# An image filter in three interleaved pairs, with one of its products on GpSimd, beside a text encoder

## The chip, the cores and the metric

One core of a Trainium2 chip runs the whole program in one launch. The metric is the device time of that launch in microseconds, from the first to the last instruction of the core and the little that lies around it. Lower is better.

## The reference, cut to what matters

Eight images of 256 x 256 are filtered, eight texts of 128 tokens pass a four-layer encoder, and both are put together (384 rows of 256) and pass one block with windowed attention and a spiking feed-forward part. The filter is what the change is about. For each image:

```python
u = sigmoid(o / EPS)
q = zeros_like(o)
for _ in range(MAXITER):                     # 10
    u_nabla = _conv(u, nabla_w)              # two differences, down and to the right
    q = q - TAU * (u_nabla[0] * vf1 + u_nabla[1] * vf0)
    q = maximum(q, 0.0)
    Tq = _conv(stack([vf1 * q, vf0 * q]), div_w)   # two differences, up and to the left
    u = sigmoid((o - Tq) / EPS)
return (o - Tq) / EPS
```

The text encoder is the ordinary one: attention with 16 heads of 16, a projection, layer norm, a feed-forward part of 1024 with relu, layer norm. The fused block: layer norm, attention of 8 heads over a window of 64 with a sink, layer norm, 256 to 1024, relu and square, 1024 to 256, and five steps of a spiking neuron, counted.

## The kernel before

**Tiles.** The filter works on two images at a time (a pair): 64 partitions for each image, four rows of 256 in each partition, 1024 elements per partition and operation. One iteration is twelve operations of VectorE over 1024 elements, all float32: columns_apart and rows_apart (the two differences of u, into fb and fa), columns_weighed and rows_weighed (times the field vf), advance_columns and advance_rows (into the state q), flux_rows and flux_cols (into p1 and p0), divergence_columns and divergence_rows (differences of these), divergence_both and divergence_out. Then filter_out on ScalarE takes the tanh for the next u (1024 elements). Twice in an iteration the border row between partitions has to be fetched by a DMA that SyncE issues: rows_below after the tanh (needed by rows_apart) and rows_above after flux_rows (needed by divergence_rows). The four pairs are filtered one after the other, ten iterations each, 40 in all; iteration it belongs to pair it // 10, and each needs the tanh of the one before.

**Text.** There are 16 blocks (4 layers x 4 pairs of texts). block_step(a, f) runs attention of block a beside the feed-forward part of block f = a - 1. On TensorE: carry_attn and project_out of f (the attention's output, with its residual), scores and values of a, turn_ffn, the eight ff1/ff2 groups of f, turn_probs and attend of a, then keys and queries of a + 1. On ScalarE: exps (one instruction and one accumulator read for each head), copies out of PSUM, norm_attn, norm_ffn. On VectorE: head_max (a minimum over PSUM, 128 x 1024), moments_attn, shift_attn, moments_ffn, reciprocals, normalise. On GpSimd: scale_attn, scale_ffn (small powers) and carry_bias (hT_r, 128 x 512). hold_clock issues transposes of the identity whose result nobody uses.

**Fusion.** fuse_first (text number 0, with the feed-forward part of the last block), fuse_step for 1 to 4, fuse_late for 5 and 6, fuse_end for 7, and fuse_last. Here hid_f takes the place of o_all, and the filter has ended by fusion 4.

**Order.** Each engine runs a list written out by hand, one function for each step and engine; the filter's operations are put between the text's in VectorE's list. BLOCK_ITERS and FUSE_ITERS say how many iterations a step holds: two in each of the 16 text steps, and 2, 1, 2, 1, 2 in fusions 0 to 4. SyncE has one queue for all loads, stores and border rows, in the order of the steps. Engines meet by semaphores alone. In the profile a line is that of the helper: L1718 is columns_apart, L1724 columns_weighed, L1731 rows_apart, L1759 flux_rows, L1775 divergence_rows, L1784 divergence_out, L1789 head_max, L1802 moments, L1822 shift_attn, L644 project_out, L539 turn_ffn or turn_attn, L658 ff1, L561 carry, L481 hT_r, L1091 and L1085 the tanh, L1104 exps, L1167 queries_out.

## Time and profile before

| | |
|---|---|
| median of 3 runs | 990.42 us (987.7 to 991.5) |
| the profiled execution's own time | 990.68 us |
| its span | 988.9 us |
| busy: TensorE, VectorE, ScalarE, GpSimd | 91%, 84%, 71%, 12% of the span |
| granted TensorE clock, mean | 0.975 |

The page gives busy time by engine, then the costliest groups of instructions. A timeline has one line for each instruction, or for several alike in a row (x8): its start, its length, the engine and line, what it writes and reads, and in brackets the idle time of the engine just before it and what ended it. The table by stretch has the busy time of each engine in a chosen stretch, the clock that TensorE was granted there (1.00 is 2.4 GHz, 0.50 is 1.2 GHz) and the DMA's share and rate.

### The profile page before, as it was taken

What the parts mean: (1) busy time and instruction counts of PE and PEld (TensorE: products, weight loads), DVE (VectorE), ACT (ScalarE), POOL (GpSimd) and SP (SyncE); (2) the same over time, 40 slices, a digit from 0 to 9 for tenths busy, and PEclk for the clock granted to TensorE, in tenths of its full rate; (3) what the DMA queues carried; (4) which work ended last, traced back from release to release, by engine and by line L of the source; (5) the groups of instructions that cost most, each with busy time, mean ns of one, the idle gap of its engine ahead of it and who ended that gap; (6) DMA issues with size and microseconds to landing.
All of it is one profiled execution on the core that took longest, in us unless ns stands there. A gap on an engine that the chain in (4) does not pass through costs nothing.

```text
span 988.9 us, 18677 instructions
## 1 busy us (share of the span) xinstructions
PE 900.7 (91%) x6860; PEld 689.1 (70%) x6860; DVE 833.7 (84%) x1160; ACT 700.3 (71%) x2252; POOL 119.5 (12%) x147
## 2 busy tenths in 40 slices
PE   6599999999999999999999997989998998999997
PEld 5377767777777777777777775767675766767675
DVE  5989999999999999999999998887799599442543
ACT  2776877887877787887786775657767686766842
POOL 5201111101101101101101111001011111000000
PEclk8699999999999999999999999799999999999999
DMA  5312120121010211010220010000001000100000
GB/s 155 113 39 80 30 96 16 58 92 43 17 48 11 71 59 36 14 48 20 66 77 17 12 38 11 12 22 12 28 17 38 17 22 11 49 27 2 18 1 32
DMA packets 24923, 38.98 MB, mean 39 GB/s; under 512 B 4000, under 2 KB 20608, under 8 KB 23552
## 3 DMA queue, kind: packets, MB, share of 16 engines
q1 hardware_dynamic: 24448, 36.74, 11.7%
q0 software_dynamic: 384, 1.05, 0.5%
q8 instruction: 55, 0.90, 0.4%
q14 instruction: 36, 0.29, 0.1%
HBM read 22.21 MB, written 5.24 MB: 28 GB/s over the span
## 4 chain that ended last, share of the span: by engine, by line
DVE 47%; PE 24%; ACT 18%; issue 8%; DMA 2%; POOL 1%; SPq 0%; DVEq 0%; POOLq 0%; ACTq 0%
ACT prob L1104 8%; PE ps_t L865 6%; DVE f L1753 4%; DVE neg_max L1789 4%; PE ps_m L876 4%; DVE f L1780 4%; DVE f L1784 4%; DVE p L1765 4%; DVE f L1775 4%; ACT u L1091 3%; DVE f L1770 3%; DVE f L1718 2%; DVE f L1737 2%; DVE f L1748 2%; DVE f L1724 2%
## 5 line engine op out<-in xcount | busy, mean ns | idle before, releaser
L1104 ACT ACTIVATE prob<-ps_s,neg_max 128x128 f32<-128x128 f32 x512 | 181.7, 407 | 4.2 <-DVE neg_max L1789 4.2
L1104 ACT ACTIVATION_READ_ACCUMULATOR prob<-ps_s,neg_max 128x1 f32 x512 | 126.4, 248 | 0.0
L669 PE MATMUL ps_t<-w,hidT 128*128 128x256 f32 x512 | 125.7, 383 | 0.0
L1112 ACT ACTIVATE probT<-ps_t 128x512 f32<-128x512 f32 x128 | 80.8, 631 | 45.1 <-PE ps_t L615 29.8
L669 PEld LDWEIGHTS ps_t<-w,hidT 128*128 128x128 f32 x512 | 91.0, 190 | 12.1 <-issue 2.8
L615 PE MATMUL ps_t<-ident,prob 128*128 128x128 f32 x512 | 82.7, 286 | 13.0 <-ACT probT L1112 8.1
L865 PE MATMUL ps_t<-km,w_fc 128*128 128x384 f32 x256 | 91.5, 492 | 1.4 <-ACT km L1302 1.4
L615 PEld LDWEIGHTS ps_t<-ident,prob 128*128 128x128 f32 x512 | 59.9, 145 | 40.1 <-ACT prob L1104 19.8
L1789 DVE TENSOR_REDUCE neg_max<-ps_s 128x8 f32<-128x1024 f32 x64 | 77.4, 1212 | 1.2 <-PE ps_s L605 1.2
L1361 ACT ACTIVATE prob<-ps_s,neg_max 128x128 f32<-128x128 f32 x192 | 54.1, 376 | 26.1 <-DVE neg_max L1970 25.7
L658 PE MATMUL ps_t<-hT_f,w 128*128 128x256 f32 x256 | 65.2, 399 | 3.3 <-ACT hT_f L1116 3.3
L554 PE MATMUL ps_s<-hT_a,w_attn 128*128 128x256 f32 x256 | 67.2, 399 | 0.8 <-ACT hT_a L1131 0.8
L865 PEld LDWEIGHTS ps_t<-km,w_fc 128*128 128x128 f32 x256 | 46.2, 190 | 26.1 <-ACT km L1302 1.9
L876 PE MATMUL ps_m<-w_pr,o_all 128*128 128x256 f32 x256 | 63.8, 385 | 0.0
L658 PE MATMUL ps_y<-hT_f,w 128*128 128x256 f32 x256 | 60.6, 379 | 0.0
L1091 ACT ACTIVATE u<-f 128x1024 f32<-128x1024 f32 x36 | 38.1, 1059 | 30.4 <-DVE f L1784 30.4
L658 PEld LDWEIGHTS ps_t<-hT_f,w 128*128 128x128 f32 x256 | 49.5, 199 | 13.2 <-ACT hT_f L1116 6.6
L1718 DVE TENSOR_TENSOR f<-u 128x1024 f32<-128x1024 f32 x40 | 48.9, 1224 | 11.3 <-ACT u L1091 9.9
L1146 ACT ACTIVATE h<-ps_y,shift_a,rstd_a 128x256 f32<-128x256 f32 x32 | 16.4, 563 | 53.2 <-DVE shift_a L1822 53.2
L554 PEld LDWEIGHTS ps_s<-hT_a,w_attn 128*128 128x128 f32 x256 | 46.9, 198 | 9.1 <-issue 3.0
L1731 DVE TENSOR_TENSOR f<-u 128x1024 f32<-128x1024 f32 x40 | 48.9, 1222 | 4.3 <-DMA u<-u 4.0
L1780 DVE TENSOR_TENSOR f<-f 128x1024 f32<-128x1024 f32 x40 | 48.9, 1222 | 3.7 <-issue 0.3
(179 smaller groups left out, 2007.4 us busy)
## 6 DMA issues: line engine op xcount, KB each, us to landing
w<-in_w SPq DMA_DIRECT2D x8, 1024.0 KB, 5.0
u<-u SPq DMA_DIRECT2D x80, 63.0 KB
p<-p SPq DMA_DIRECT2D x80, 63.0 KB
w_attn<-in_w_attn SPq DMA_DIRECT2D x4, 768.0 KB, 4.7
out<-w SPq DMA_DIRECT2D x7, 384.0 KB, 2.6
o_all<-in_o SPq DMA_DIRECT2D x4, 512.0 KB, 4.2
filtered<-f_out SPq DMA_DIRECT2D x4, 512.0 KB, 2.8
x<-filtered SPq DMA_DIRECT2D x8, 256.0 KB, 2.8
```

Of the source, the lines that this page charges most:

```text
L554: last = mm(dst, w_attn[:, c, D * w + P * m:D * w + P * m + P], hT_a[:, k % 2, c], start=(c == 0), stop=(c == KC - 1))
L615: last = tr(ps_t[:, 1, P * hh:P * hh + P], prob[:, n % 2, 4 * half + hh], ident[:])
L658: last = mm(ff_banks[j % 2][:, D * (m % 2):D * (m % 2) + D], w1[:, c, P * m:P * m + P], hT_f[:, c], start=(c == 0), stop=(c == KC - 1))
L669: last = mm(ps_t[:, 0, D * t:D * t + D], hidT[:, m, P * t:P * t + P], w2[:, m], start=False, stop=(m == MC - 1), skip_group_check=True)
L865: last = mm(ps_t[:, m % 2, 0:TOK], w_fc[:, c, P * m:P * m + P], xn2T[:, c], start=(c == 0), stop=(c == KC - 1))
L876: last = mm(dst, hid_f[:, m, P * t:P * t + P], w_pr[:, m], start=(m == 0), stop=(m == MC - 1))
L1091: A(u[:, 0:RPP, 0:IMG], fa, ACT.Tanh, scale=0.25).then_inc(s["act_tanh"], 1)
L1104: last = A(prob[:, n % 2, hh], ps_s[n % 2][:, hh], ACT.Exp, scale=-1.0, bias=neg_max[:, n % 2, hh:hh + 1], accum_out=den)
L1112: A(probT[:, 4 * half:4 * half + 4].rearrange("p h k -> p (h k)"), ps_t[:, 1], ACT.Copy).then_inc(s["act_pT"], 1)
L1718: tt(fb, u[:, 0:RPP, 1:], u[:, 0:RPP, 0:IMG], ALU.subtract).then_inc(s["u_cols"], 1)
L1780: tt(fa, fa, fb, ALU.add).then_inc(s["div_rc"], 1)
L1789: dve.tensor_reduce(neg_max[:, n % 2], ps_s[n % 2][:], AX.X, ALU.min).then_inc(s["dve_max"], 1)
```

## The change

Three pairs are now in work at once: iteration j belongs to pair j % 3 in its round j // 3, for 30 iterations, all in the text's steps; the fourth pair has its ten in the fusion steps. Each of the three has its own u and q (u_ring, q_ring; two of them lie in qz and xn2, which the fusion needs only later), while fa, fb, p0 and p1 are shared. divergence_out writes into the pair's u, and the tanh works in place. The text's steps hold 1, fourteen times 2, and 1 iterations, the fusion steps 2 each. In text steps 1 to 14 the product columns_weighed of the first iteration is computed by GpSimd (weigh_columns), ahead of scale_attn in its queue; in step 0, the last step and the second iterations VectorE does it. The last text step has lists of its own (seam_step). In the first step the weights and images 1 and 2 are issued by SyncE behind the first rows_above, images 1 ahead of the weights and images 2 behind them, and first_tanh of pairs 1 and 2 stand in ScalarE's list. The lists of all steps are set anew; below are those of a text step on VectorE, and what moves on TensorE and ScalarE is told after the diff.

```diff
-BLOCK_ITERS = [2, 2, 2, 2, 2, 2, 2, 2, 2, 2, 2, 2, 2, 2, 2, 2]
+BLOCK_ITERS = [1, 2, 2, 2, 2, 2, 2, 2, 2, 2, 2, 2, 2, 2, 2, 1]
-FUSE_ITERS = [2, 1, 2, 1, 2, 0, 0, 0]
+FUSE_ITERS = [2, 2, 2, 2, 2, 0, 0, 0]
+RING = PAIRS - 1
+def pair_of(j):
+    return j % RING if j < TEXT_ITERS else RING
...
+        u_ring = [in_rows(u_own[:]), in_rows(qz[:].rearrange("p a c n -> p (a c n)")), in_rows(u_third[:])]
...
 # GpSimd
+            def weigh_columns(it):
+                pool.wait_ge(s["u_cols"], it + 1)
+                pool.tensor_tensor(fb, fb, vf[:, 1], ALU.mult).then_inc(s["u_cols_v"], 1)
...
+            def block_step(k, it):
+                weigh_columns(it)
                 scale_attn(k)
                 carry_bias(k)
+                scale_ffn(k)
...
 # SyncE, each text step
                 for i in range(its):
+                    if it + i + 1 < TEXT_ITERS and k:
+                        rows_below(it + i + 1)
                     rows_above(it + i)
                     if k == 0:
-                        (first_weights if i == 0 else first_ff_out)()
+                        load_images(1)
+                        first_weights()
+                        first_ff_out()
+                        load_images(2)
+                        rows_below(it + i + 1)
...
 # VectorE
             def columns_apart(it):
+                u = u_ring[ring_of(it)]
                 dve.wait_ge(s["act_tanh"], it + 1)
+                if it:
+                    dve.wait_ge(s["div_rc"], it)
...
             def divergence_out(it):
                 dve.wait_ge(s["div_rc"], it + 1)
-                stt(fa, o_all[:, it // ITERS], 4.0, fa, ALU.mult, ALU.subtract).then_inc(s["dve_div"], 1)
+                stt(u_ring[ring_of(it)][:, 0:RPP, 0:IMG], o_all[:, pair_of(it)], 4.0, fa, ALU.mult, ALU.subtract).then_inc(s["dve_div"], 1)
...
+            def block_step(a, f, it):
                 columns_apart(it)
+                rows_apart(it)
                 moments_attn(f)
                 head_max(a, 0)
+                head_max(a, 1)
+                shift_attn(f)
+                advance_columns(it)
+                rows_weighed(it)
+                advance_rows(it)
+                flux_rows(it)
+                flux_cols(it)
+                divergence_columns(it)
+                divergence_rows(it)
+                divergence_both(it)
+                divergence_out(it)
+                columns_apart(it + 1)
+                head_max(a, 2)
+                columns_weighed(it + 1)
+                rows_apart(it + 1)
+                advance_columns(it + 1)
+                rows_weighed(it + 1)
+                head_max(a, 3)
+                advance_rows(it + 1)
+                reciprocals(a, 0)
+                flux_rows(it + 1)
+                flux_cols(it + 1)
+                moments_ffn(f)
+                divergence_columns(it + 1)
+                divergence_rows(it + 1)
+                reciprocals(a, 1)
+                normalise(a, 0)
+                divergence_both(it + 1)
+                normalise(a, 1)
...
+                divergence_out(it + 1)
+                restart()
```

On TensorE a text step now has turn_ffn behind turn_probs(a, 0, 0), attend(a, 1) ahead of carry_ffn, and at its end ff2's last group, turn_attn(a + 1), attend(a, 2), turn_probs(a, 3, 0), turn_rden(a, 0), keys(a + 1, 0), turn_probs(a, 3, 1), keys(a + 1, 1), attend(a, 3), turn_rden(a, 1), queries(a + 1). On ScalarE exps(a, 0, 0) stand ahead of norm_attn, then probs_out(a, 0, 0) and ffn_in; values_out comes behind exps(a, 1, 1), filter_out(it) ahead of hidden_out(f, 3), and filter_out(it + 1) is the step's last. In the first step positions_first leads VectorE's list, and filter_out(0) stands ahead of queries_out(1) on ScalarE. In the last text step x_out(0), fuse_keys and the rest of fusion 0's start are spread between the step's own calls, with one iteration. In fuse_first the list of VectorE begins with six filter operations (columns_apart, columns_weighed, advance_columns, rows_apart, rows_weighed, advance_rows) ahead of moments_attn; before there were three. In the fusion steps calls trade places with neighbours on all three engines.

## Rows read from the trace of the kernel before

**Rows 1.** busy time (us), share of the span and instructions, from the page
```profile
PE 900.7 (91%) x6860; PEld 689.1 (70%) x6860; DVE 833.7 (84%) x1160; ACT 700.3 (71%) x2252; POOL 119.5 (12%) x147
```

**Rows 2.** by stretch: length, busy us of PE, PEld, DVE, ACT, POOL, clock, DMA, GB/s
```profile
0.00:54.40 54.40, 34.70 (x220) 26.46 (x221) 39.02 (x57) 26.80 (x95) 19.94 (x35) 0.78 0.47 134
...
308.85:345.40 36.55, 34.06 (x254) 26.70 (x253) 35.63 (x44) 28.18 (x103) 4.58 (x5) 1.00 0.16 51
...
565.55:608.95 43.40, 38.33 (x273) 30.14 (x271) 42.08 (x64) 30.04 (x103) 6.52 (x7) 0.96 0.07 25
608.95:660.20 51.25, 42.69 (x358) 33.63 (x356) 43.81 (x74) 28.72 (x72) 5.15 (x9) 0.90 0.04 11
660.20:702.95 42.75, 42.16 (x346) 31.04 (x347) 29.01 (x53) 31.16 (x77) 3.97 (x4) 0.96 0.07 22
702.95:746.50 43.55, 41.14 (x346) 30.02 (x346) 41.03 (x64) 31.28 (x78) 5.72 (x4) 1.00 0.06 19
746.50:792.55 46.05, 42.62 (x347) 30.88 (x347) 35.05 (x60) 32.03 (x79) 3.96 (x4) 0.96 0.09 30
792.55:836.10 43.55, 41.13 (x346) 30.02 (x347) 41.33 (x65) 31.28 (x78) 5.72 (x4) 1.00 0.06 19
...
617.00:629.00 12.00, 10.20 (x85) 8.23 (x86) 10.84 (x16) 7.75 (x23) 1.27 (x1) 0.58 0.04 12
```

**Rows 3.** timeline (start, us, engine, line, operation, idle before), VectorE, front of step 8
```profile
309.98 1.23 DVE L1718 TENSOR_TENSOR f<-u 128x1024 f32<-128x1024 f32 x1 [0.39 <-ACT u L1091]
311.24 1.23 DVE L1724 TENSOR_TENSOR f<-f,vf 128x1024 f32<-128x1024 f32 x1
312.38 0.75 DVE L1802 BATCH_NORM_STATS2 stats_a<-ps_y 128x6 f32<-128x256 f32 x2
...
313.33 1.19 DVE L1789 TENSOR_REDUCE neg_max<-ps_s 128x8 f32<-128x1024 f32 x1
314.57 0.16 DVE L1822 SCALAR_TENSOR_TENSOR shift_a<-mv_a,rstd_a 128x2 f32<-128x2 f32 x1
```

**Rows 4.** timeline, TensorE, same step
```profile
309.58 1.99 PE L644 MATMUL ps_y<-w_attn,attnT 128*128 128x256 f32 x8 [0.15 <-DVE attnT L1798]
...
315.84 0.66 PE L539 MATMUL ps_y<-ident,h 128*128 128x128 f32 x4 [1.27 <-ACT h L1146]
...
318.15 1.99 PE L658 MATMUL ps_t<-hT_f,w 128*128 128x256 f32 x8 [0.25 <-ACT hT_f L1116]
...
329.21 0.66 PE L561 MATMUL ps_t<-ident,hT_r 128*128 128x128 f32 x4 [0.60 <-POOL hT_r L481]
```

**Rows 5.** one group of the page, ScalarE's exps (busy us, mean ns)
```profile
L1104 ACT ACTIVATE prob<-ps_s,neg_max 128x128 f32<-128x128 f32 x512 | 181.7, 407 | 4.2 <-DVE neg_max L1789 4.2
```

**Rows 6.** timeline, GpSimd at 26 us and in step 8
```profile
26.51 0.29 POOL L450 TENSOR_SCALAR_AFFINE_SELECT mask<-mask 64x128 bf16<-64x128 bf16 x1
26.94 1.08 POOL L449 TENSOR_SCALAR_AFFINE_SELECT mask<-mask 64x128 bf16<-64x128 bf16 x1
...
328.11 1.04 POOL L481 TENSOR_TENSOR hT_r<-hT_f,cols 128x512 f32<-128x512 f32 x1 [13.65 <-DVE f L1784]
```

**Rows 7.** timeline, VectorE in the first step
```profile
26.58 1.29 DVE L1775 TENSOR_TENSOR f<-p 128x1024 f32<-128x1024 f32 x1
...
42.92 1.18 DVE L1759 SCALAR_TENSOR_TENSOR p<-f,vf 128x1024 f32<-128x1024 f32 x1
...
47.16 1.22 DVE L1775 TENSOR_TENSOR f<-p 128x1024 f32<-128x1024 f32 x1 [0.67 <-DMA p<-p]
```

**Rows 8.** the table by stretch, two microseconds in which weights are loaded
```profile
48.00:50.00 2.00, 2.00 (x24) 1.37 (x22) 1.86 (x3) 1.06 (x3) 0.00 (x0) 0.80 0.98 414
```

**Rows 9.** timeline, ScalarE, end of the first step
```profile
54.61 0.60 ACT L1167 ACTIVATE qT<-ps_s 128x512 f32<-128x512 f32 x1 [0.20 <-PE ps_s L554]
```

**Rows 10.** timeline, VectorE, fusion 0
```profile
610.82 1.23 DVE L1731 TENSOR_TENSOR f<-u 128x1024 f32<-128x1024 f32 x1 [2.56 <-DMA u<-u]
```

**Rows 11.** timeline, TensorE, fusion 0
```profile
617.35 0.66 PE L822 MATMUL ps_s<-ident,prob 128*128 128x128 f32 x4 [3.07 <-ACT prob L1361]
```

More of the change, by code:

```diff
@@ L687, in block_step @@
                 turn_probs(a, 0, 0)
+                turn_ffn(f)
                 ff1(f, 0)
@@ L1856, in block_step @@
                 head_max(a, 2)
[L1857 to L1860 removed]
+                reciprocals(a, 0)
                 head_max(a, 3)
[L1862 to L1869 removed]
@@ L1870, in block_step @@
-                reciprocals(a, 0)
-                if its > 1:
-                    advance_rows(it + 1)
+                copy_text_first()
+                moments_x(0)
+                norm_x_first()
+                normalise(a, 0)
+                scale_biases()
                 reciprocals(a, 1)
-                if its > 1:
-                    flux_rows(it + 1)
-                    flux_cols(it + 1)
                 moments_ffn(f)
-                if its > 1:
-                    divergence_columns(it + 1)
-                    divergence_rows(it + 1)
-                    divergence_both(it + 1)
@@ L1905, in first_step @@
                 advance_rows(0)
-                flux_rows(0)
-                flux_cols(0)
-                divergence_columns(0)
-                head_max(0, 0)
-                head_max(0, 1)
-                divergence_rows(0)
-                divergence_both(0)
-                divergence_out(0)
                 positions_rest()
-                columns_apart(1)
-                columns_weighed(1)
-                rows_apart(1)
-                advance_columns(1)
+                reciprocals(0, 0)
@@ L2097, in fuse_step @@
[L2097 to L2109 removed]
+                tile_max(n, 2, 1)
@@ L2110, in fuse_step @@
+                columns_apart(it + 1)
+                tile_normalise(n, 1)
+                columns_weighed(it + 1)
+                rows_apart(it + 1)
+                advance_columns(it + 1)
+                tile_normalise(n, 2)
+                rows_weighed(it + 1)
+                shift_tokens(n + 1)
+                advance_rows(it + 1)
+                flux_cols(it + 1)
+                flux_rows(it + 1)
                 residual(n)
```

681 lines of the change are left out of this document (358 added, 323 removed).

## The prediction, made blind

> **What bounds the kernel now.** I read the page's busy times first [rows 1]: TensorE is busy for 91% of the span and VectorE for 84%, so the shares alone do not say which of them sets the end. The table by stage does [rows 2]. The reader is to compare, in each stage, the length with the two busy times. A text step (steps 2 to 12 of the 15 are alike) takes 36.55 us, VectorE works 35.63 of them and TensorE 34.06: VectorE is the bound, and TensorE, with 2.5 us idle, is close behind. In the fusion steps behind 660 us TensorE leads. The spans of the profiled execution are 988.9 us and its own time is 990.68; I count changes of the span and add them to 990.68, which stands 0.26 above the median of the runs shown, 990.42.
>
> The timelines of one text step [rows 3, 4] show how the two engines hang together. VectorE's queue has no gap but 0.39 us, in which the first difference of the step waits for ScalarE's tanh. An operation of 1024 elements takes 1.22 us, but the next starts 1.14 us after it if it does not need its result and 1.26 us after it if it does (311.24 to 312.38, 309.98 to 311.24). TensorE waits 1.27 us for the normalised rows (ScalarE, behind shift_a), 0.25 us for hT_f and 0.60 us for GpSimd's hT_r, the last because hT_r waits for divergence_out.
>
> **The change part by part.**
> Text steps 1 to 14, VectorE. One of 24 filter operations leaves its queue (columns_weighed of the first iteration): 1.14 us. The wait for the tanh goes, since the next iteration belongs to another pair: 0.39 us. Differences of columns and rows now stand beside each other, so that about five operations start 0.12 us sooner: 0.6 us. Against that, flux_rows no longer has head_max behind it. In the first step flux_rows starts at 42.92 and divergence_rows, held by the border rows that come by DMA, at 47.16: 4.24 us [rows 7]. The new first iteration puts flux_cols and divergence_columns between them, 1.14 + 1.26 + 1.14 = 3.54 us: 0.70 us of new wait. VectorE's floor is 36.55 - 1.14 - 0.39 - 0.6 + 0.7 = 35.1 us.
>
> GpSimd's product. The trace has no product of this size there. hT_r, half as many elements, takes 1.04 us [rows 6]; twice that is 2.1 us, and with a fixed part less, so 1.9 to 2.1. The second question is when it gets at its data. The same affine_select takes 0.29 us and, once VectorE has begun an operation with two operands in SBUF (L1775, 26.58 to 27.87), 1.08 us: it ends at 28.02, just behind it [rows 6, 7]. So I let the product begin when rows_apart, which VectorE starts right behind columns_apart, is over: 2.3 us after the step's first difference, done at 4.4. VectorE meanwhile reads PSUM (moments, two head_max) and has its next use of fb, advance_columns, at 1.14 + 1.14 + 0.95 + 2 x 1.2 + 0.1 = 5.7 us. The product is therefore hidden, with 1.3 us to spare. Behind it on GpSimd stands scale_attn, with shift_attn, norm_attn and turn_ffn waiting. From the end of moments to shift_a, which waits for that pair of operations, there are 1.2 us now (313.4 to 314.57) [rows 3]; begun at 4.4 the pair ends at about 5.5, and shift_attn is due at 5.6, because head_max(a, 1) stands ahead of it. Cost 0 to 0.3 us.
> The Trainium skill, "SBUF — State Buffer", section "Who interferes with whom", says that of a VectorE operation with two SBUF inputs and a GpSimd operation that reads SBUF the one issued first holds the shared port for its whole length. The rows show that with GpSimd as the loser; the opposite order, which would speak against this change, is a rival below.
>
> Text steps, TensorE. Its calls stay the same. From the start of project_out to the first ff1 there are 8.57 us now (309.58 to 318.15) [rows 4]. In the new order, from project_out's start: moments at 2.1, head_max(a, 0) to 4.3, the exps of four heads (0.41 us each, a little overlapped, so 1.5) to 5.8 [rows 5], norm_attn to 6.8, turn_ffn to 7.5, probs_out and ffn_in to 8.7; rows_apart, now ahead of moments, can add 0.3. So 8.7 to 9.0: nothing is gained here, for what head_max and exps gain by being early, norm_attn loses by coming behind them. From that ff1 to the next project_out it is now 36.55 - 8.57 = 27.98 us, of which 0.60 (hT_r), 0.15 and some 0.5 of short waits are idle: 26.7 of work. hT_r comes sooner, since divergence_out ends about 17.4 us after project_out's start and carry_ffn now also has attend ahead of it: its wait goes. What is late next is head_max(a, 3), moved behind four filter operations: it ends at 25.3, the exps behind it at 28.1, when TensorE reaches turn_attn at 28.2. The tie costs some 0.2 us. So the step is 8.9 + 26.7 + 0.2 = **35.8 us**, 0.75 less than now. The bounds are VectorE's floor of 35.1 and 36.5, if the short waits stay. For 14 steps: **-10.5 us** (-20 to -1).
>
> First step (54.4 us). One iteration instead of two. The exps of the second row half wait for head_max behind the first iteration today; in the new order they begin about 3.5 us sooner. But the SP queue issues weights and images 1 and 2 (3.3 MB) only behind flux_rows, at about 40 us, and first_tanh(2), which waits for image 2, stands ahead of queries_out(1) on ScalarE. The window at 48 us moved 414 GB/s [rows 8]; 3.3 MB are 8 us, plus 2 of latency, plus 3.5 of issues before the last: image 2 lands at 51 to 53. Two tanh and queries_out later it is 53 to 55, against 54.61 + 0.60 now [rows 9]. The gain shrinks to **-2 us** (-5 to +2).
>
> Seam (565.55 to 608.95, 43.4 us) [rows 2]. One iteration fewer takes some 12 operations, 14 us, from VectorE's 42.08; TensorE's 38.33 then decide, with waits. The 43.4 contain a front of about 10.6 us and a rest of 32; the front falls by 1.7 (no tanh of a new pair), the rest by about 1.5 as norm_x_first and normalise come sooner: **-3 us** (-4.5 to 0).
>
> Fusion 0 (51.25 us). VectorE's first operation waits 2.56 us for border rows of an image whose tanh came last in the step before, ahead of moments_attn; TensorE waits 3.07 us at 617.35 behind it [rows 10, 11], and from 617 to 629 has a granted clock of 0.58, mostly the level of 1.2 GHz [rows 2]. In the new order that border is ready one step ahead. Six filter operations (6.9 us) then lie ahead of moments_attn, beside fuse_queries, project_out and tile_scores (7.3 us): moments come some 1.3 us earlier. If the clock then holds, up to 5 us more are saved. I take half: **-4 us** (-8 to 0).
>
> Fusion 1 to 4. Steps with one iteration and two are not told apart by VectorE but by the clock: 42.75 (one), 43.55 (two), 46.05 (one; granted clock 0.96), 43.55 (two) [rows 2]. With two everywhere at 43.5: +0.75 and -2.55, **-2 us** (-4 to +3). The late steps only change orders: **-0.5** (-3 to +2).
>
> Sum: -10.5 - 2 - 3 - 4 - 2 - 0.5 = -22, so 990.7 - 22 = **968.5 us**.
>
> **The rivals.**
> (a) TensorE is the bound and keeps its waits: the product on GpSimd frees VectorE for nothing. For it: TensorE's front does not shrink. Against: the 0.60 us of hT_r have a visible cause that goes. Text steps 36.3: -3.5 instead of -10.5, seams as above: 975.5 us.
> (b) VectorE's floor decides, and TensorE's waits close with it: text steps 35.0, -21.5, total about 957.5 us. For it: 35.63 of 36.55 busy now. Against: the chain of 8.7 us and the exps behind head_max(a, 3).
> (c) GpSimd holds what VectorE's rows_apart needs. The place is rows_apart, right behind columns_apart, in 14 steps; it decides if GpSimd's product begins ahead of rows_apart. Price: it then waits the product out, about 2.1 us, and moments, head_max and the whole chain behind it too: 35.8 + 2.1 = 37.9, 14 x 2.1 = 29 us: 998 us, slower. Against it: a successor on VectorE starts 0.08 us before its forerunner ends [rows 3], ahead of any signal to GpSimd. The page named above gives the rule by which this would happen.
> (d) TensorE's clock. The text steps have it in full with waits of 1.27 and 0.25 us at the front; the waits that go before a fall are of the size of 3.07 us. New waits of about 0.2, 0.5 and 1.1 us at the front might bring it down once per step, at some 1.7 us, what fusion 3 loses with a granted clock of 0.96 over 46.05 us [rows 2]: 24 us, no change, 992 us.
>
> **How the numbers follow.** Forecast 0.62, (a) 0.14, (b) 0.12, (c) 0.07, (d) 0.05. The range takes in (a) and (b) and the bounds of seams and first step on either side: 950 to 986; (c) and (d) lie outside. About 0.5% (5 us) is what a measurement of this kernel can tell from no change. Faster by more: 0.86, from the forecast, (a) and (b), less their upper ends; within it: 0.07; slower: 0.07.
>
> **What would show it.** In the new profile: steps from carry to carry of 35.8 us; the product at 1.9 to 2.1 us, starting as rows_apart ends; no wait of advance_columns for GpSimd; divergence_rows of the first iteration waiting 0.7 us for its border; no wait of TensorE for hT_r; in fusion 0 no wait of rows_apart for a DMA. Product times over 2.5 us, rows_apart over 1.3 us, or a granted clock below 1.00 in the text steps would make the prediction wrong; so would image 2 landing after 55 us.

## The result and the profile after

The changed kernel takes 980.61 us (median of 4 runs, 978.6 to 981.55), the one before 990.96 us beside it (987.7 to 994.61): ratio 0.989, 95% interval 0.986 to 0.992. It is faster by 10.4 us where 22 were forecast, so less than half of the gain came; 980.61 lies inside the range of 950 to 986. The profiled execution has a span of 979.8 us, against 988.9, with a mean granted clock of 0.977 against 0.975.

The page's busy times, and the table by stretch (length, then busy us of PE, PEld, DVE, ACT, POOL, then clock, DMA share, GB/s) for step 0, step 1, a steady step (9), step 14 and the last; then fusions 0 to 4; then seven microseconds of step 14. They answer to [rows 1, 2].

```profile
PE 897.0 (92%) x6860; PEld 688.2 (70%) x6860; DVE 815.7 (83%) x1146; ACT 704.7 (72%) x2252; POOL 165.5 (17%) x165
```

```profile
0.00:51.44 51.44, 32.31 (x221) 24.97 (x222) 24.47 (x45) 25.72 (x94) 18.92 (x39) 0.83 0.47 140
51.44:90.08 38.64, 34.64 (x254) 27.95 (x253) 34.77 (x42) 27.57 (x99) 7.81 (x6) 0.96 0.21 71
340.97:376.58 35.61, 33.57 (x253) 26.84 (x252) 34.24 (x42) 28.60 (x103) 8.62 (x6) 1.00 0.09 31
519.43:559.05 39.62, 36.21 (x254) 28.88 (x253) 35.94 (x45) 28.83 (x102) 8.62 (x6) 0.91 0.07 24
559.05:599.78 40.73, 38.45 (x273) 29.73 (x271) 31.62 (x53) 29.00 (x103) 3.88 (x7) 0.96 0.14 46
599.78:644.25 44.47, 37.86 (x358) 30.18 (x357) 40.30 (x71) 29.35 (x74) 4.92 (x9) 1.00 0.04 10
644.25:687.87 43.62, 43.05 (x347) 30.99 (x347) 39.49 (x62) 29.60 (x75) 3.17 (x4) 0.96 0.06 19
687.87:734.10 46.23, 42.63 (x346) 29.59 (x347) 44.75 (x68) 32.17 (x79) 3.17 (x4) 1.00 0.08 26
734.10:779.82 45.72, 43.38 (x347) 30.71 (x347) 44.75 (x68) 32.19 (x79) 3.17 (x4) 0.96 0.09 27
779.82:825.48 45.66, 42.46 (x346) 29.57 (x347) 44.72 (x68) 32.18 (x79) 3.17 (x4) 1.00 0.09 27
528.00:535.50 7.50, 6.13 (x20) 4.79 (x20) 6.74 (x7) 4.92 (x21) 0.00 (x0) 0.54 0.06 18
```

Stage by stage, before to after, with the forecast's term behind it:

| stage | before | after | change | forecast |
|---|---|---|---|---|
| step 0 | 54.4 | 51.4 | -3.0 | -2 |
| steps 1 to 14 | 511.1 | 507.6 | -3.5 | -10.5 |
| seam | 43.4 | 40.7 | -2.7 | -3 |
| fusion 0 | 51.25 | 44.5 | -6.8 | -4 |
| fusions 1 to 4 | 175.9 | 181.2 | +5.3 | -2 |
| late steps and end | 152.8 | 154.3 | +1.5 | -0.5 |

The sum is -9.2, the difference of the spans -9.1. Two terms carry the miss: fusions 1 to 4 by 7.3 us and the text steps by 7. Some stages differ between executions without any edit in them: step 0 took 51.1 to 53.1 us in the traces of the runs below that leave it alone, and the last stretch 28.9 or 30.6 us, with or without a fall of the clock.

The steady text step came out close to its forecast of 35.8: 35.6. Its front, on VectorE, GpSimd and TensorE (timelines: start, length, operation, idle time before it), answers to [rows 3, 4, 6]:

```profile
341.40 1.22 DVE L1823 TENSOR_TENSOR f<-u_third 128x1024 f32<-128x1024 f32 x1
342.54 1.22 DVE L1837 TENSOR_TENSOR f<-u_third 128x1024 f32<-128x1024 f32 x1
343.67 0.76 DVE L1910 BATCH_NORM_STATS2 stats_a<-ps_y 128x6 f32<-128x256 f32 x2
...
344.63 2.32 DVE L1897 TENSOR_REDUCE neg_max<-ps_s 128x8 f32<-128x1024 f32 x2
347.00 0.16 DVE L1930 SCALAR_TENSOR_TENSOR shift_a<-mv_a,rstd_a 128x2 f32<-128x2 f32 x1
```

```profile
342.70 3.27 POOL L522 TENSOR_TENSOR f<-f,vf 128x1024 f32<-128x1024 f32 x1 [4.21 <-DVE f L1823]
345.93 0.19 POOL L499 TENSOR_TENSOR var_eps_a<-mv_a,eps_c 128x2 f32<-128x2 f32 x1
...
359.04 1.86 POOL L518 TENSOR_TENSOR hT_r<-hT_f,cols 128x512 f32<-128x512 f32 x1 [12.15 <-DVE u_third L1892]
```

```profile
341.41 1.89 PE L693 MATMUL ps_y<-w_attn,attnT 128*128 128x256 f32 x8
...
350.10 1.56 PE L707 MATMUL ps_t<-hT_f,w 128*128 128x256 f32 x6 [1.11 <-ACT hT_f L1199]
```

VectorE's rows_apart (L1837, 342.54) has begun when the product on GpSimd (L522) starts at 342.70, and keeps its 1.22 us; the product ends at 345.97, 2.2 us behind the end of rows_apart at 343.76. shift_a follows at 347.00, at once behind head_max. TensorE's ff1 starts 8.69 us behind project_out (8.7 forecast). hT_r takes 1.86 us instead of 1.04, beside the next columns_apart, and TensorE no longer waits for it in this step.

### The profile page after: what moved, and what is told of

It is laid out like the page before. It is cut to its first block, busy times and chain, and to the rows that moved or that the text cites. A ratio compares the mean times of both kernels' runs of the same rounds, so it can differ in the third digit from the quotient of the medians.

```text
span 979.8 us, 18722 instructions
## 1 busy us (share of the span) xinstructions
PE 897.0 (92%) x6860; PEld 688.2 (70%) x6860; DVE 815.7 (83%) x1146; ACT 704.7 (72%) x2252; POOL 165.5 (17%) x165
## 4 chain that ended last, share of the span: by engine, by line
DVE 41%; PE 32%; issue 10%; ACT 9%; DMA 5%; SPq 2%; POOL 0%; DVEq 0%; another core or an unknown queue 0%; POOLq 0%; ACTq 0%
PE ps_t L941 5%; DVE neg_max L1897 5%; ACT prob L1187 4%; DVE f L1837 4%; DMA p<-p 3%; PE ps_s L603 3%; PE ps_t L664 3%; PE ps_t L718 3%; DVE p L1867 3%; PE ps_m L952 3%; DVE f L1823 2%; DVE f L1843 2%; DVE f L1888 2%; PE ps_t L707 2%; DVE f L1883 2%
## 5 line engine op out<-in xcount | busy, mean ns | idle before, releaser
L1187 ACT ACTIVATION_READ_ACCUMULATOR prob<-ps_s,neg_max 128x1 f32 x512 | 120.1, 235 | 0.0
L718 PE MATMUL ps_t<-w,hidT 128*128 128x256 f32 x512 | 118.9, 379 | 0.0
L718 PEld LDWEIGHTS ps_t<-w,hidT 128*128 128x128 f32 x512 | 93.5, 190 | 10.7
L707 PE MATMUL ps_t<-hT_f,w 128*128 128x256 f32 x256 | 68.2, 412 | 17.3 <-ACT hT_f L1199 17.3
L603 PE MATMUL ps_s<-hT_a,w_attn 128*128 128x256 f32 x256 | 65.1, 390 | 0.8 <-ACT hT_a L1214 0.8
L518 POOL TENSOR_TENSOR hT_r<-hT_f,cols 128x512 f32<-128x512 f32 x16 | 28.2, 1762 | 193.3 <-DVE u_third L1892 63.3
L1883 DVE TENSOR_TENSOR f<-p 128x1024 f32<-128x1024 f32 x40 | 48.9, 1223 | 13.0 <-DMA p<-p 12.9
L522 POOL TENSOR_TENSOR f<-f,vf 128x1024 f32<-128x1024 f32 x14 | 44.8, 3200 | 76.8 <-DVE f L1823 76.8
L2080 DVE TENSOR_REDUCE rmax<-ps_s 128x4 f32<-128x512 f32 x48 | 32.8, 683 | 23.9 <-PE ps_s L888 23.9
L952 PEld LDWEIGHTS ps_m<-w_pr,o_all 128*128 128x128 f32 x256 | 45.5, 190 | 7.2 <-issue 1.1
```

The lines of the kernel that those rows point to most:

```text
L522: pool.tensor_tensor(fb, fb, vf[:, 1], ALU.mult).then_inc(s["u_cols_v"], 1)
L603: last = mm(dst, w_attn[:, c, D * w + P * m:D * w + P * m + P], hT_a[:, k % 2, c], start=(c == 0), stop=(c == KC - 1))
L707: last = mm(ff_banks[j % 2][:, D * (m % 2):D * (m % 2) + D], w1[:, c, P * m:P * m + P], hT_f[:, c], start=(c == 0), stop=(c == KC - 1))
L718: last = mm(ps_t[:, 0, D * t:D * t + D], hidT[:, m, P * t:P * t + P], w2[:, m], start=False, stop=(m == MC - 1), skip_group_check=True)
L952: last = mm(dst, hid_f[:, m, P * t:P * t + P], w_pr[:, m], start=(m == 0), stop=(m == MC - 1))
L1187: last = A(prob[:, n % 2, hh], ps_s[n % 2][:, hh], ACT.Exp, scale=-1.0, bias=neg_max[:, n % 2, hh:hh + 1], accum_out=den)
```

## The experiments

All stages named are of the profiled executions; a time of the whole is the median. "After" is 980.6 us.

### The product back on VectorE

```diff
 # VectorE, block_step
                 rows_apart(it)
+                columns_weighed(it)
 # GpSimd, block_step
-                weigh_columns(it)
```

> The changed kernel with GpSimd's product given back to VectorE, behind rows_apart, in text steps 1 to 14; nothing else. Theory (the text step is held by the chain moments, head_max, exps, layer norm, ff1 on one side and by VectorE's queue of 34.3 us busy on the other, both near 35.6 us): the product ahead of moments delays both by 1.14 us, so text steps of 36.7 to 36.8 us instead of 35.62 and about 995 us in all (+14 to +16). Rival 1 (TensorE alone is the bound, the product's place is worth nothing): text steps stay within 0.2 us of 35.62, 980.6 us in all. Rival 2 (GpSimd's product harms more than it gives, by making rows_apart or scale_attn late): text steps get shorter, under 35.5 us.

Measured 1003.03 us (1001.8 to 1005.07), 22 us more than after and 8 more than the theory said. Two of its steps in the table by stretch, the same work in both:

```profile
165.03:201.60 36.57, 33.56 (x254) 26.83 (x252) 35.22 (x43) 28.56 (x103) 5.40 (x5) 1.00 0.19 65
388.19:425.73 37.54, 34.80 (x253) 28.05 (x252) 35.31 (x43) 28.66 (x103) 5.39 (x5) 0.95 0.05 15
```

At full clock a step takes 36.57 us, 0.96 more than after and just what it took before the change [rows 2]. So in a steady step all of the gain is the product's place; three pairs in turn and the new order together pay nothing beyond it. But nine of the steps 3 to 13 were above 37.4 us, with a granted clock of 0.95 (0.91 in step 3): TensorE goes to 1.2 GHz for a stretch. That is rival (d)'s mechanism, and it costs 1 us a step here (2.2 in step 3).

Step 1 did not change: 38.62 us with no product on GpSimd, 38.64 with it.

```profile
51.09:89.71 38.62, 34.64 (x253) 27.94 (x252) 34.47 (x43) 27.45 (x99) 5.47 (x5) 0.96 0.22 73
```

```profile
53.88 1.23 DVE L1836 TENSOR_TENSOR f<-qz 128x1024 f32<-128x1024 f32 x1 [1.21 <-DMA qz<-qz]
```

### The same, with TensorE's wait filled

```diff
 # TensorE, block_step
                 turn_ffn(f)
+                pe_.wait_ge(s["act_pT"], 8 * a + 1)
+                for hh in range(8):
+                    tr(ps_t[:, 1, P * (hh % 4):P * (hh % 4) + P], ident[:], ident[:])
```

> The kernel of the first experiment (product back on VectorE, 1003.0 us) with eight more turns of the identity on TensorE behind turn_ffn in each text step, about 0.5 us of work laid into its wait for ScalarE's turned operand; their results are read by nobody. Theory (the falls of TensorE's clock in that experiment come with TensorE's short waits, so filling one of them keeps the clock): steps that took 37.5 us with one stretch at half clock take 36.6 again, total 993 to 997. Rival (the clock falls for another reason, or the turns delay ff1): steps stay at 37.5 or become 38, total 1003 to 1010.

Measured 992.74 us (988.96 to 995.05), 10.3 less. TensorE in one step without the turns, then with them, and that step's stretch:

```profile
396.68 0.66 PE L587 MATMUL ps_y<-ident,h 128*128 128x128 f32 x4 [0.26 <-ACT h L1228]
398.45 3.55 PE L706 MATMUL ps_t<-hT_f,w 128*128 128x256 f32 x8 [1.11 <-ACT hT_f L1198]
```

```profile
394.02 0.66 PE L587 MATMUL ps_y<-ident,h 128*128 128x128 f32 x4 [0.26 <-ACT h L1231]
394.52 1.09 PE L738 MATMUL ps_t<-ident 128*128 128x128 f32 x8
395.80 1.56 PE L706 MATMUL ps_t<-hT_f,w 128*128 128x256 f32 x6 [0.19 <-ACT hT_f L1201]
```

```profile
385.54:422.06 36.52, 34.47 (x261) 27.68 (x260) 35.22 (x43) 28.56 (x103) 5.39 (x5) 1.00 0.05 15
```

The wait of 1.11 us before ff1 becomes work (1.09 us of it, not the 0.5 expected), the clock holds in 9 of the steps 2 to 13 against 3 there, and ff1 starts no later, 10.26 us after the step's start in both. So the falls hang on TensorE's waits, not on the product as such. What the product on VectorE adds is the first of the three waits: 1.38 us where the changed kernel has 0.24.

### GpSimd first

```diff
 # VectorE, block_step
                 columns_apart(it)
-                rows_apart(it)
                 moments_attn(f)
+                rows_apart(it)
```

> The changed kernel with one pair of operations exchanged on VectorE in the text steps: moments_attn ahead of rows_apart, so that GpSimd's product starts while VectorE reads PSUM and rows_apart comes when it is running. Theory (whichever of the two starts first keeps the other out to its end, GpSimd as well as VectorE): the product takes 2.35 us instead of 3.27, rows_apart 2.5 to 2.8 us instead of 1.22, head_max starts about 1.5 us later in the step and the step takes 36.6 to 37.2 us: 995 to 1002 us in all. Rival (only GpSimd is ever held up; the 2.75 us of rows_apart in step 1 had to do with its late border rows): rows_apart stays at 1.22 us and the step within 0.3 us of 35.62, or shorter, because moments come 1.14 us sooner.

Measured 1011.11 us (1008.33 to 1012.12). One step, on VectorE and on GpSimd:

```profile
357.74 1.22 DVE L1823 TENSOR_TENSOR f<-u_third 128x1024 f32<-128x1024 f32 x1
359.68 0.76 DVE L1910 BATCH_NORM_STATS2 stats_a<-ps_y 128x6 f32<-128x256 f32 x2 [0.72 <-PE ps_y L693]
...
360.64 1.83 DVE L1837 TENSOR_TENSOR f<-u_third 128x1024 f32<-128x1024 f32 x1
```

```profile
359.03 2.35 POOL L522 TENSOR_TENSOR f<-f,vf 128x1024 f32<-128x1024 f32 x1 [4.20 <-DVE f L1823]
```

Undisturbed, the product takes 2.35 us, and rows_apart, begun 1.6 us after its start, takes 1.83 instead of 1.22: it ends 1.09 us behind the product (361.38), nearly as if it had begun where the product ended. That is rival (c)'s mechanism. Only 0.6 us of the 1.3 to 3.7 us that a step lost are the port; the rest are moments that wait 0.72 us for project_out, the later shift_a, and clock falls in 11 of the steps 1 to 13, which took 36.9 to 39.3 us.

### The shares of iterations, in the old kernel

```diff
-BLOCK_ITERS = [2, 2, 2, 2, 2, 2, 2, 2, 2, 2, 2, 2, 2, 2, 2, 2]
+BLOCK_ITERS = [2, 2, 2, 2, 2, 2, 2, 2, 2, 2, 2, 2, 2, 2, 1, 1]
-FUSE_ITERS = [2, 1, 2, 1, 2, 0, 0, 0]
+FUSE_ITERS = [2, 2, 2, 2, 2, 0, 0, 0]
```

> The kernel before, its pairs still one after the other and its orders untouched, with only the iterations dealt out as the changed kernel's fusion has them: 2 in text steps 0 to 13, 1 in steps 14 and 15, and 2, 2, 2, 2, 2 in fusions 0 to 4. Theory (a fusion step with two iterations holds VectorE for about 44.8 us; the 43.55 us that such a step took before was so short because its last operations ran in the step behind it, which had one iteration): fusions 2 to 4 take 45.5 to 46 us each, fusions 1 to 4 together 180 to 183 us instead of 175.9. Rival (what made them long in the changed kernel is the new orders there, TensorE being the bound at 41 to 42.6 us busy): fusions 2 to 4 stay at 43.5 us when the clock holds. The two text steps with one iteration should take 3 to 8 us less together than the 81.3 us of before, so the whole lies between 983 and 992 us by the theory.

Measured 993.2 us (989.5 to 996.91), ratio to before 1.002 (0.999 to 1.004). Fusions 1 to 4 took 43.26, 46.45, 46.45 and 47.70 us, 183.9 together against 175.9, with VectorE at 44.7 to 44.9 us in the last three. Fusion 4 has a fall of the clock in it that it lacked before, some 1.2 us of the 8; the profiled execution is the slowest of the ten. Of the steps relieved, the last text step and fusion 0 gave 5.1 us back (41.47 and 48.09), and step 14 nothing: it took 37.92 us (37.93 before), though VectorE was busy for 24.7 us there instead of 36.6. So two iterations in every fusion step cost about 7 to 8 us whatever the rest of the change does: the step forecast at 43.5 is not there. And one step shows that VectorE's busy time alone does not set a text step's length.

### What holds a fusion step: four prices

Filter products of the last pair's later iterations narrowed:

```diff
-                tt(fb, fb, vf[:, 1], ALU.mult).then_inc(s["u_cols_v"], 1)
+                few = (slice(0, RPP), slice(0, IMG)) if it < TEXT_ITERS + 2 else (slice(0, 1), slice(0, 64))
+                tt(fb[:, few[0], few[1]], fb[:, few[0], few[1]], vf[:, 1, few[0], few[1]], ALU.mult).then_inc(s["u_cols_v"], 1)
```

(and the same for fa)

> The changed kernel with the two filter products of the last image pair's iterations 2 to 9 (those of the fusion steps) cut from 1,024 columns to 64: a part of the filter's weighing is left out there, so this is a price, not a version. VectorE then holds some 41 us of a fusion step with two iterations where it held 44.8. Theory (fusions 1 to 4 are bound by VectorE): fusions 2 to 4 go from 45.5 to 46.2 us to about 43, TensorE's own 42 to 43 becoming the bound, and the five fusion steps together lose 6 to 9 us: 972. Rival (they are held by the chain of products, softmax and turns on TensorE and ScalarE): they stay at 45.7 and the total stays within 2 us of 980.6.

Measured 978.53 us (977.32 to 979.29); fusions 2 to 4 took 45.0, 44.9 and 45.0. The first maxima ahead (in fuse_late the delayed count follows in the same way):

```diff
 # VectorE, fuse_step
-                columns_apart(it)
                 tile_max(n, 0, 0)
                 tile_max(n, 0, 1)
+                if n > 1:
+                    count_spikes(n - 2, 1)
+                    count_spikes(n - 2, 2)
+                columns_apart(it)
...
-                count_spikes(n - 1, 1)
-                count_spikes(n - 1, 2)
                 restart()
```

> The changed kernel with VectorE's order at the seam of two fusion steps set anew: the first two score maxima ahead of the columns' difference and ahead of the last four operations of the spike count, which follow them. Theory (the fusion steps with two iterations are held by two bounds of nearly the same size: VectorE's work, 44.8 us, and the chain from project_out through residual, the filter's tail, the spike count, the first maxima and exponentials back to TensorE, which is why 4 us less of products gave only 0.7 us a step): with the chain cut by 5 us only VectorE's work is left, fusions 2 to 4 take 44.9 to 45.2 us, total 978 to 980. Rival (no such chain): they stay at 45.7 or the count's delay costs elsewhere, total 980 to 983.

Measured 991.27 us (988.71 to 992.8); fusions 2 to 4 took 48.9, 50.4 and 48.9. Both together:

> Both edits at once: the last pair's filter products of the fusion steps cut to 64 columns (a part of the filter's weighing is left out there, so this is a price) and the first maxima ahead of the columns' difference and of the spike count's last four operations. Theory of two bounds: with both lifted, fusions 2 to 4 fall to TensorE's own 43.2 to 43.6 us where each edit alone leaves them at 45.0, total 972 to 975. Rival (a third thing holds them, such as the softmax work of ScalarE): they stay at 44.9.

Measured 981.46 us (980.43 to 983.21); fusions 2 to 4 took 45.9, 45.9 and 47.2. The spike count narrowed:

```diff
-                    link(stt(spikes, y, LEVELS[2], spikes, ALU.is_ge, ALU.add))
+                    link(stt(spikes[:, 0:64], y[:, 0:64], LEVELS[2], spikes[:, 0:64], ALU.is_ge, ALU.add))
```

(and the three that follow)

> The changed kernel with four of the six operations of the spike count (those at the seam of two fusion steps) cut from 768 to 64 columns: the count of the levels is left out for the other columns, so this is a price. VectorE holds 41.8 us instead of 44.8, and all of what is taken away stands between TensorE's project_out and the first maximum of the next step. Theory (the bound is the chain over that seam): fusions 2 to 4 fall to 43.4 to 44.0 us where 4 us of products taken from all over the step left 45.0; total 973 to 976. Rival (only VectorE's total counts, with some 4 us of waits it can't avoid): 45.0, total 978.

Measured 975.28 us (974.8 to 975.76); fusions 2 to 4 took 44.4, 44.2 and 44.2. Fusion 3 by stretch, narrowed products first, then maxima ahead, both, and the narrowed count:

```profile
733.98:778.91 44.93, 42.08 (x346) 29.72 (x346) 40.91 (x68) 31.92 (x79) 3.17 (x4) 1.00 0.09 27
```

```profile
736.82:787.24 50.42, 44.81 (x346) 31.97 (x347) 45.03 (x68) 32.16 (x79) 3.17 (x4) 0.93 0.08 24
```

```profile
733.03:778.92 45.89, 41.95 (x347) 29.82 (x347) 40.92 (x68) 31.88 (x79) 3.17 (x4) 1.00 0.09 27
```

```profile
733.04:777.25 44.21, 41.70 (x347) 29.79 (x347) 42.00 (x68) 31.84 (x79) 3.17 (x4) 1.00 0.09 27
```

The theory of two bounds fell: with both edits the step takes 45.9 us, not 43.5. Products worth 3.8 us of VectorE bring 0.75 us a step (45.7 to 45.0); 2.8 us of count, at the seam of two steps, bring 1.5. An order that only moves that work behind the maxima loses 3 to 5 us. VectorE at that seam in the run with the maxima ahead shows why:

```profile
737.41 1.22 DVE L1892 SCALAR_TENSOR_TENSOR u_own<-o_all,f 128x1024 f32<-128x1024 f32 x1
740.92 0.69 DVE L2080 TENSOR_REDUCE rmax<-ps_s 128x4 f32<-128x512 f32 x1 [2.28 <-PE ps_s L888]
```

The scores do not exist earlier. What stood ahead of the maxima filled a wait, and 2.3 us of idle time (4.0 with a second such wait in the step) cannot be made good by an engine that has 45 us to do. In the changed kernel VectorE has no wait at all in fusion 3; with 3.8 us of products taken away it waits 1.3 us for the scores and 1.7 for another result of TensorE. With the maxima ahead the same narrowing brings 3.0 us in fusion 2 (48.9 to 45.9), not 1.2. The reading that fits all four is that the step is bound by VectorE's total in a loop with TensorE, where work of VectorE counts for a half at the seam and a fifth elsewhere; no run shows that loop directly. None of the four reached the 43.5 us of the forecast; that last 0.7 us stays open.

### A second product for GpSimd, in the fusion steps

```diff
 # GpSimd
-            def fuse_step(n):
+            def fuse_step(n, it):
+                weigh_columns(it)
 # VectorE, fuse_step
                 tile_max(n, 0, 1)
-                columns_weighed(it)
                 rows_apart(it)
```

> The changed kernel with the first iteration's column product of fusions 1 to 4 given to GpSimd too, as in the text steps. By the text steps' price (VectorE 1.22 us shorter, 0.15 to 0.2 us later at rows_apart) each fusion step with two iterations loses 0.7 to 1.1 us: total 977 if fusions are bound by VectorE throughout. Rival: GpSimd's other work there (the scaled queries and the turned operands' share) comes 2.4 to 3.3 us later behind the product, and the scores wait for it: fusions stay at 45.7 or grow by up to 2 us each, total 980 to 988.

Measured 986.28 us (984.85 to 988.07): fusions 2 to 4 took 46.9, 48.3 and 48.0. VectorE and GpSimd:

```profile
742.01 1.22 DVE L1824 TENSOR_TENSOR f<-u_own 128x1024 f32<-128x1024 f32 x1
743.14 0.68 DVE L2081 TENSOR_REDUCE rmax<-ps_s 128x4 f32<-128x512 f32 x1
743.86 1.81 DVE L2082 TENSOR_SCALAR neg_max<-rmax,sink 128x4 f32<-128x4 f32 x1
```

```profile
743.30 2.34 POOL L522 TENSOR_TENSOR f<-f,vf 128x1024 f32<-128x1024 f32 x1 [9.44 <-DVE f L1824]
```

An operation of 128x4 values, the second half of a maximum, takes 1.81 us instead of 0.23: it ends with the product, at 745.67 against 745.64. The reduction of PSUM ahead of it kept its 0.68. TensorE then waits 2.2 us for the exponentials, where it waited 0 before. Neither theory had this place; the same edit with rows_apart right behind columns_apart was to heal it:

> The changed kernel with the first maxima ahead as in the experiment before the last, and the first column product of fusions 1 to 4 given to GpSimd, so that the rows' difference and not a small operation of the maximum stands behind the columns' difference when GpSimd starts. Theory (that GpSimd product cost 2.5 us a step in the earlier attempt because a scaling of 128x4 values was held 1.81 us by it, on the way to TensorE): here the product costs as in the text steps, VectorE holds 43.7 us and fusions 2 to 4 take 43.8 to 44.3, total 974 to 977. Rival (the product's place in a fusion step costs whatever stands next to it): 46.5 to 48 a step, total 983 to 988.

Measured 997.57 us (996.11 to 999.92); to be held against the 991.27 of the maxima ahead alone. The order at the product was right now, and something else cost time:

```profile
750.29 1.22 DVE L1838 TENSOR_TENSOR f<-u_own 128x1024 f32<-128x1024 f32 x1
753.76 1.23 DVE L1856 SCALAR_TENSOR_TENSOR f<-f 128x1024 f32<-128x1024 f32 x1 [2.25 <-POOL f L522]
```

rows_apart keeps 1.22 us, but advance_columns, which stands right behind it in the list, waits 2.25 us for the product. In the text step moments and two head_max, 3.3 us that read PSUM, lie between the two. That cover, not the order alone, makes the product free there.

### One pair after the other

```diff
 def ring_of(j):
-    return j % RING if j < TEXT_ITERS else RING
+    return j // ITERS
 def round_of(j):
-    return j // RING if j < TEXT_ITERS else j - TEXT_ITERS
+    return j % ITERS
```

(and the iteration before, the first tanh of pairs 1 to 3 and the order of rows_below and rows_above as that requires)

> The changed kernel with the three text pairs' iterations in their old succession, one pair to its end before the next, all else (product on GpSimd, new orders of the engines, shares) as it is: the part 'three in turn' taken back alone. Theory (the orders of VectorE and SyncE rest on it: an iteration that starts right behind the divergence of the same pair waits for its tanh on ScalarE and for the border rows' transfer, 3 us from producer to consumer, at both iterations of a step): a text step takes 40 to 42 us where it takes 35.6, total 1050 to 1075. Rival (the transfers and the tanh are hidden anyway, the turn is worth what the forecast gave it, 0.7 us a step with the wait for the pair's own input): 36.3 a step, total 989 to 995.

Measured 1104.59 us (1103.27 to 1105.92). Step 8 by stretch, and VectorE's waits in it:

```profile
363.28:408.04 44.76, 36.23 (x253) 28.70 (x252) 34.87 (x42) 28.88 (x103) 6.92 (x6) 0.89 0.06 18
```

```profile
DVE f L1821 <- ACT qz L1175: 6.8, 2, 3.9
DVE f L1835 <- DMA qz<-qz: 1.8, 1, 1.8
DVE f L1881 <- DMA p<-p: 0.7, 1, 0.7
```

The mechanism is the expected one, its price larger: 9.1 us a step instead of 4.4 to 6.4. 8.6 us of VectorE's waits in a step are for the tanh and its border; TensorE's clock falls to 0.89. Three in turn and the new orders gain nothing in a steady step without the product's place, as the first experiment showed, but three in turn are what lets columns_apart and rows_apart stand together ahead of the product. (The old order had a wait of 0.39 us for the tanh at this place [rows 3].)

### Places in the text steps

Images 2 ahead of the weights (SyncE, first step):

```diff
                         load_images(1)
+                        load_images(2)
                         first_weights()
-                        first_ff_out()
-                        load_images(2)
                         rows_below(it + i + 1)
+                        first_ff_out()
```

> The changed kernel with one order changed in SyncE's queue of the first step: image 2 is issued right behind image 1, ahead of all weights, and the border rows of pair 1 ahead of the last 1 MB of weights. Theory (step 1's 38.64 us, 3.0 over its neighbours, come from ScalarE's wait of 3.04 us for image 2, with the queries and TensorE's scores 2.83 us late behind it, and from rows_apart, which begins late and then finds GpSimd's product running): ScalarE no longer waits for image 2, rows_apart of iteration 1 takes 1.22 us and not 2.75, step 1 takes 35.6 to 36.5 us, the whole 977 to 979 us. Rival (the weights, now later, take the place: project_out of step 0 waits for w_attn or ff1 for w1): step 1 stays over 38 us and the whole at 980.6 or above.

Measured 979.67 us (978.52 to 980.11), the same as after within the spread. Step 1 went from 38.6 to 35.0 us, step 0 from 51.4 to 53.2 (up to 53.1 in runs that leave it alone). Falls of the clock came in other steps (step 4 at 36.55, step 10 at 36.83, fusion 5 at 44.28) and went from step 6 and from the last.

The LayerNorm of the finished pair behind the next step's shift:

```diff
 # VectorE, block_step (and so in seam_step)
                 shift_attn(f)
+                if f - 1 >= BLOCKS - PAIRS:
+                    norm_ffn_last(f - 1)
...
-                if f >= BLOCKS - PAIRS:
-                    norm_ffn_last(f)
```

> The changed kernel with the LayerNorm of the finished text pair (norm_ffn_last of steps 13 and 14) put behind the next step's shift of the attention instead of at the end of its own step. Theory (step 14's 39.6 us against 35.6 comes from TensorE waiting 1.75 and 1.11 us behind that LayerNorm and from the fall of its clock that follows): step 14 takes 36.5 to 37.5 us with no fall of the clock in it, and the total is 977 to 978. Rival (the fall comes anyway and the work only moves): step 15 takes what step 14 gives back, total within 1 us of 980.6.

Measured 977.4 us (976.02 to 978.94). Step 14 took 37.5 us instead of 39.6, the last text step and fusion 0 0.6 and 0.4 us more. TensorE's wait of 1.75 us in it fell to 0.17, but a shorter fall of the clock stayed (0.95 over the step), against the theory.

Besides that, the tanh of the fusion steps behind x2_out:

```diff
 # ScalarE, fuse_step
                 x2_out(n - 1)
+                if n > 1:
+                    filter_out(it - 1)
...
-                filter_out(it + 1)
```

> The LayerNorm of the finished pair behind the next step's shift (977.4 us alone), and in fusions 1 to 4 ScalarE's tanh of the second iteration behind the next step's turned rows instead of ahead of the window's values. Theory (TensorE's ff1 waits 0.44 us for the turned rows behind that tanh of 1.07 us, and VectorE needs the tanh only 2.3 us later): 0.4 us off each of four steps, total 975 to 976.5. Rival (VectorE's columns' difference is then late, or the bound lies elsewhere): 977 to 979.

Measured 978.81 us (977.91 to 980.68): no gain over 977.4. Fusions 2 to 4 stayed at 45.7, only fusion 5 fell from 43.2 to 42.8. TensorE's wait of 0.44 us there was no bound in these steps.

All of these, the tanh too though it gained nothing, with the filled wait before ff1:

> The edits that gained, together: image 2 loaded ahead of the weights, the LayerNorm and the tanh moved as in the run before, and eight turns of the identity laid into TensorE's wait for ff1 in each text step. Theory (the falls of the clock to its lower level in steps 6 and 14 follow TensorE's waits and cost 0.9 us each; the filled wait keeps it): step 1 at 35 us, step 14 at 36.6, no step above 36.6 between, total 970 to 974. Rival (the fall moves to another step, as it did with image 2 ahead alone, where 3.7 us were gained in step 1 and given back in steps 4, 10 and the end): 975 to 978.

Measured **972.99 us** (972.58 to 973.41), ratio to before 0.982 (0.979 to 0.985), 7.6 us below the changed kernel, with nothing left out. Steps 1 and 14:

```profile
52.06:87.02 34.96, 34.29 (x262) 27.76 (x261) 33.18 (x42) 26.96 (x99) 8.68 (x6) 1.00 0.24 89
516.03:553.11 37.08, 34.69 (x261) 27.58 (x260) 35.73 (x45) 28.70 (x102) 8.62 (x6) 1.00 0.07 26
```

The clock now holds from step 1 to step 14 of the profiled execution (1.00 in both rows), and the 3.7 us of the images stay gained. Step 14 takes 37.1 us, not 36.6, with a wait of 1.5 us for hT_r, and step 6 still takes 36.24 us with the clock up. The filled wait was not run alone on the changed kernel, so its share of the 7.6 us is not shown.

## Why the prediction was off, point by point

**Fusions 1 to 4: the step that failed.** "With two everywhere at 43.5" took the length of fusions 2 and 4 before [rows 2] for that of any step with two iterations. But their neighbours had one, and the work of the two spilled into them: VectorE was busy for 41 us there and 44.75 now, when no neighbour takes any. In the kernel before, fusion 3 begins at 746.50, and work of the step ahead of it still stood in VectorE's queue until 752.8, for 6.3 us, against 2.4 us at fusion 2's start (the last count ends at 705.3). The 3.9 us between them are what 41 lacks to 44.75:

```profile
747.74 1.22 DVE L1784 SCALAR_TENSOR_TENSOR f<-o_all,f 128x1024 f32<-128x1024 f32 x1
...
751.85 0.96 DVE L2014 SCALAR_TENSOR_TENSOR w<-hidT,w 128x768 f32<-128x768 f32 x1
```

The rows had it: 41.03 and 29.01 differ by 12.0, while an iteration is twelve operations at 1.14 us or more, 14. VectorE's work in the four steps adds up to 146.4 us there; two iterations more make 174, all of the 4 x 43.5 that were forecast, with no room for a wait (now 173.7 us of 181.2). Two premises went with it. "In the fusion steps behind 660 us TensorE leads" held only while VectorE had three iterations for two steps. And "not told apart by VectorE but by the clock" was misread: fusion 1 took 42.75 us at the same granted clock of 0.96 at which fusion 3 took 46.05 [rows 2]; VectorE's 29.01 against 35.05 tells them apart. Measured +5.3 instead of -2; the shares alone cost 7 to 8 us in the old kernel.

**Text steps: the steady step right, the term wrong.** -0.93 a step against -0.75; ff1 8.69 us behind project_out, no wait for hT_r, 0.65 us for the border row against 0.70. Multiplying by 14 was the error: eight of the fourteen gained 0.9 us each, and the sum is -3.5. Elsewhere something else stands:

- Step 1 lost 3.1 us against the old one (35.5). The forecast had the landing of image 2 right (53 us; ScalarE waits 3.04 us for it until 54.06) and priced it in step 0 alone. It delays queries_out(1) in the next step (55.97 now, 54.61 before [rows 9]), and TensorE waits 2.83 us for it. So the 3.0 us that step 0 gained are lost again here, and that the term for step 0 came out was luck of where the two are parted. With image 2 ahead of the weights the step took 35.0. The product had also begun first there, once, since rows_apart waited for its border, and held rows_apart as in rival (c); but the step was as long with the product on VectorE, so the image set its length and not the port:

```profile
53.10 2.35 POOL L522 TENSOR_TENSOR f<-f,vf 128x1024 f32<-128x1024 f32 x1 [20.35 <-DVE f L1823]
```

```profile
53.77 2.75 DVE L1837 TENSOR_TENSOR f<-qz 128x1024 f32<-128x1024 f32 x1 [0.76 <-DMA qz<-qz]
```

- Step 14 took 39.6 us (37.9 before). norm_ffn_last of step 13, 1.7 us, stands ahead of divergence_out, and the whole front of the next step behind that; TensorE waits 1.75 and 0.26 us, goes to 1.2 GHz at 528.4, and waits 1.11 us more; the clock is 0.54 over seven microseconds in the table above. The forecast did not look at what these two steps hold besides:

```profile
527.38 0.66 PE L664 MATMUL ps_t<-ident,prob 128*128 128x128 f32 x4 [1.75 <-ACT prob L1187]
...
530.45 3.78 PE L707 MATMUL ps_t<-hT_f,w 128*128 128x256 f32 x8 [1.11 <-ACT hT_f L1199]
```

- Step 6 had a fall of the clock without a new wait: 36.5 us. It isn't the whole of it, as the step took 36.24 without a fall in the last experiment.
- Step 7 gained 0.3 us only, with a wait of 0.5 us for hT_r, and steps 5 and 10 0.5 and 0.1, as they had taken 36.1 before. Why these steps differ from their neighbours stays open.

A granted clock below 1.00 in the text steps was one of the prediction's own signs of being wrong, and it came in steps 1, 6 and 14. Rival (d) did not come once per step, as it was priced, but in part, and it is what the first experiment lost besides the product. Filling the wait was worth 10 us there.

**The product.** 1.9 to 2.1 us were taken from hT_r; undisturbed it is 2.35, and the mean of the 14 is 3.20 with the time behind rows_apart in it. A product over 2.5 us was a sign of being wrong as well; it came (3.27 in the steady step), since the profile counts the time behind rows_apart as the product's, where the forecast had it start later. It was hidden all the same, ending at about 4.6 us after the step's first difference instead of 4.4. The Trainium skill's rule ("SBUF — State Buffer", section "Who interferes with whom"), that the one issued first holds the port, agrees with these traces in both directions: rows_apart 1.22 us when first, 1.83 and 2.75 when second.

**Seam and fusion 0.** -2.7 against -3, -6.8 against -4. In fusion 0 the clock is 1.00 in place of 0.90 [rows 2]: all of it came back, not the half that I took. **Late steps**: +1.5 against -0.5, from a fall of the clock in the last stretch, which most of the runs above with the same late steps do not have.

## What to carry to other kernels

A step is not its own length when the engine that bounds it may run on into the next: before giving every step what the fullest held, add up the bounding engine's work over several steps, and do not go by the lengths. Price per step only what is alike, and read the odd steps (first, last, those with an extra norm) each by itself. Work moved to GpSimd was free where VectorE had its two-operand operation under way first and then read PSUM for as long as the product lasted; both conditions failed in turn when the same product was put into the fusion steps.

## What the runs showed of the hardware

- The port between VectorE and GpSimd also holds tiny operations: 128x4 values took 1.81 us instead of 0.23 beside a GpSimd product of 2.34 us, while reductions from PSUM beside it kept their 0.68 and 1.2 us.
- In the kernel with the product on VectorE, TensorE has waits of about 1.4, 0.26 and 1.11 us in a row in each text step, and its clock fell to 1.2 GHz in 9 of the steps 2 to 13: in eight of them during the third wait, in step 3 ahead of it, at about 1 us a step (2.2 in step 3). With 1.09 us of unused turns laid into the third wait it fell in 3 of the 12. With the product on GpSimd the waits are 0.24, 0.26 and 1.11 us, and it stayed up in 11 of 12.
